# The weighted sum of a chunk in one slot of the schedule in place of four

### What is the reference?

```python
# per layer; HEADS = 12, HEAD = 32, HIDDEN = 384
q, k, v = x @ Wq.T, x @ Wk.T, x @ Wv.T + bv
a = einsum('bnhd,bmhd->bhnm', q, k) * HIDDEN ** -0.5 + bias[:, None]   # bias: 2 * adj, then adj
a = softmax(where(all(a == 0, -1), -inf, a), -1)                        # nan -> 0
o = einsum('bhnm,bmhd->bnhd', a, v).reshape(B, N, HIDDEN)
x = layernorm(x + o @ Wo.T + bo)
```

### Which lines change?

Two constants change, and with them what is derived from them: `PIECE` becomes 8, all 64 matmuls of a chunk's weighted sum stand in slot 11 after the chunk's first one, the turn of the inverse row sums follows them in that slot, `SLOT_INVERSE` goes from 14 to 11 and `SLOT_NORM` from 15 to 12. The 8 value turns of a step go from slots 5 to 12 to slots 3 to 10. The rest of the timetable stays. (The diff also drops 21 blank lines at the head of the file, by which the line numbers of the new kernel are lower.)

```diff
-PIECES = 4
+PIECES = 1
 PIECE = TILES // PIECES
 SLOT_SUM = CHUNK + 3
 SLOT_INVERSE = SLOT_SUM + PIECES - 1
 SLOT_NORM = SLOT_INVERSE + 1
...
-TIMETABLE = {("V", t): [(5 + t, 2)] * 3 for t in range(TILES)}
+TIMETABLE = {("V", t): [(3 + t, 2)] * 3 for t in range(TILES)}
```

### Where does the old version spend its time?

How to read it: one execution, slowest core, us unless ns; L and a number is a source line. 1 busy time by engine, 2 the same in 40 slices (tenths; PEclk the granted TensorE clock), 3 DMA queues, 4 the chain that set the end, 5 groups by cost and what they waited for, 6 DMA issues and landing times.

```text
span 4134.1 us, 91629 instructions
## 1 busy us (share of the span) xinstructions
PE 4064.5 (98%) x31104; PEld 2701.2 (65%) x31104; DVE 3279.0 (79%) x5636; ACT 2962.9 (72%) x5313; POOL 857.9 (21%) x1873
## 2 busy tenths in 40 slices
PE   6999999999999999999999999999999999999998
PEld 3666666666666666666666666666666666666665
DVE  3787878878788787887878888787887888878786
ACT  3776867767677676867768677686776867768675
POOL 1122122221122212222211222121222122211222
PEclk8999999999999999999999999999999999999999
DMA  4332333424234242333423333243332334323331
GB/s 127 85 111 74 105 93 105 120 68 110 81 103 120 69 113 81 102 112 83 119 68 102 105 91 111 74 113 95 94 109 72 107 95 108 110 74 99 94 78 37
DMA packets 268419, 394.55 MB, mean 95 GB/s; under 512 B 61200, under 2 KB 147344, under 8 KB 267920
## 3 DMA queue, kind: packets, MB, share of 16 engines
q1 hardware_dynamic: 259216, 362.07, 32.7%
q0 software_dynamic: 8704, 26.22, 1.8%
HBM read 161.56 MB, written 25.17 MB: 45 GB/s over the span
## 4 chain that ended last, share of the span: by engine, by line
PE 97%; ACT 1%; issue 1%; DVE 1%; SPq 0%; DMA 0%; POOL 0%; DVEq 0%; ACTq 0%; POOLq 0%
PE ps_turn L531 34%; PE ps_out L552 19%; PE ps_scores L519 17%; PE ps_shared L462 12%; PE ps_shared L494 6%; PE ps_shared L482 6%; PE ps_out L503 2%; PE ps_shared L472 1%; SPq L326 0%; ACT probs L631 0%; DMA x_in<-in_x 0%; DVE probs_turned L710 0%; ACT x_turned L614 0%; DMA w_even<-in_weights 0%; ACT probs_turned L640 0%
## 5 line engine op out<-in xcount | busy, mean ns | idle before, releaser
L687 DVE CUSTOM_DVE_ANT_0 probs<-ps_scores,adj_sb,factors 128x1024 f32<-128x1024 f32 x1536 | 1966.7, 1280 | 145.8 <-PE ps_scores L519 116.3
L631 ACT ACTIVATE probs<-probs,neg_max 128x1024 f32<-128x1024 f32 x1536 | 1760.0, 1146 | 116.8 <-DVE neg_max L687 113.4
L531 PEld LDWEIGHTS ps_turn<-ident,probs 128*128 128x128 f32 x12288 | 1385.6, 141 | 537.9 <-issue 378.1
L531 PE MATMUL ps_turn<-ident,probs 128*128 128x128 f32 x12288 | 1628.7, 275 | 9.1 <-ACT probs_turned L640 3.8
L640 ACT ACTIVATE probs_turned<-ps_turn 128x512 f32<-128x512 f32 x1536 | 917.7, 597 | 856.3 <-PE ps_turn L531 840.7
L710 DVE COPY probs_turned<-ps_turn 128x512 f32<-128x512 f32 x1536 | 1055.1, 687 | 463.4 <-PE ps_turn L531 448.5
L519 PE MATMUL ps_scores<-k_stack,q_stack 128*128 128x512 f32 x3072 | 1201.4, 472 | 18.9 <-issue 10.6
L552 PE MATMUL ps_out<-probs_turned,values 128*32 128x256 f32 x12288 | 821.6, 385 | 0.8 <-ACT probs_turned L640 0.8
L519 PEld LDWEIGHTS ps_scores<-k_stack,q_stack 128*128 128x128 f32 x3072 | 498.9, 191 | 166.7 <-issue 81.0
L552 PEld LDWEIGHTS ps_out<-probs_turned,values 128*32 128x32 f32 x12288 | 321.2, 109 | 412.2 <-issue 247.0
L333 POOL TENSOR_TENSOR part_lo<-part_lo,part_hi 128x512 f32<-128x512 f32 x188 | 241.8, 1286 | 1446.4 <-ACT part_hi L610 1274.5
(11 more groups left out here) (39 smaller groups left out, 1603.3 us busy)
## 6 DMA issues: line engine op xcount, KB each, us to landing
adj_sb<-in_adj SPq DMA_DIRECT2D x64, 1024.0 KB, 5.2
k_stack<-part_hi SPq DMA_DIRECT2D x768, 64.0 KB, 2.0
k_stack<-part_lo SPq DMA_DIRECT2D x768, 64.0 KB, 2.0
q_stack<-part_hi SPq DMA_DIRECT2D x760, 64.0 KB, 2.0
q_stack<-part_lo SPq DMA_DIRECT2D x760, 64.0 KB, 2.0
out<-res POOLq DMA_DIRECT2D x126, 192.0 KB, 2.5
x_in<-out SPq DMA_DIRECT2D x66, 192.0 KB, 3.4
x_in<-in_x SPq DMA_DIRECT2D x64, 192.0 KB, 3.3
```

The lines of the kernel that those rows point to most:

```text
L531: last = nc.tensor.transpose(ps_turn[:, half, P * k:P * (k + 1)], probs[:, n % RING, HALF * half + P * k:HALF * half + P * (k + 1)], ident[:])
L631: nc.scalar.activation(probs[:, n % RING, :], probs[:, n % RING, :], ACT.Exp, bias=neg_max[:, c % 2, col:col + 1], scale=-1.0, accum_out=r ...
L687: nc.vector.tensor_tensor_reduce(out=probs[:, n % RING, :], in0=ps_scores[:, n % 2, :], in1=adj_sb[:, qt, :], scale=consts[:, fr.odd, 0:1] ...
```

### How fast was the old version?

| | before |
|---|---|
| time, median of 3 runs (lowest to highest) | 4134.36 us (4133.84 to 4136.85) |
| span of the profiled execution | 4134.1 us |
| TensorE busy | 4064.5 us (98%) |
| VectorE busy | 3279.0 us (79%) |
| ScalarE busy | 2962.9 us (72%) |
| GpSimd busy | 857.9 us (21%) |
| TensorE's share of the chain that ended last | 97% |

### What was expected?

The prediction took TensorE, 98% busy, to bound the kernel: 4134 us plus 264 us lost in chunks less 58 us from saved starts, about 4340; it predicted 4345 us, range 4265 to 4430.

### What happened to the run time?

The edit cost 4.3% of the run time.

| | before | after |
|---|---|---|
| time, median | 4134.19 us | 4311.94 us |
| ratio to before (95% interval) | | 1.0427 (1.0412 to 1.0442) |
| span of the profiled execution | 4134.1 us | 4312.1 us |
| granted TensorE clock, mean | 0.995 | 0.994 |
| TensorE busy | 4064.5 us (98%) | 4036.4 us (94%) |

A forecast was written before the change was run, and what follows sets the result against it.

The forecast's parts named there:

- The change moves TensorE's work and removes none; the freed slots become VectorE's.: In a chunk's three emptied slots TensorE has 1.49 us to do, VectorE 2.05 us, some 2.1 us with hand-overs.
- A chunk loses about 1.5 us, 176 of the 192 chunks do, 264 us in all.: Chunks whose freed slots are not filled by value turns and turned inputs: 176 of 192 lose 1.5 us, 264 us.
- From the end of the sum to the scores after the fourth turn it takes 6.7 us, of which 5.2 us are TensorE's own work.: After the sum, TensorE reaches the next scores in about 6.7 us; four turns and three scores take 5.2 us.
- Normalising falls into a slot that VectorE bounds.: After the sum, VectorE's normalising, 0.4 us, now stands in a slot that VectorE bounds.
- Starting the sum once in place of four times returns 58 us.: One piece starts once, not four times; at 0.1 us a start beyond the matmuls, 58 us return over 192 chunks.
- TensorE's fourth turn waits for VectorE.: After the sum, the fourth turn waits for VectorE's one half moved, three shifts, two more moves and normalising.
- ScalarE's queue during the sum: During the 4.0 us sum, slot 11's exponential and moves queue behind the turn that follows the sum.
- The way to the other side: Starts cost 0.3 us each, 173 us return, and run-ahead hides VectorE's excess: about 3960 us; faster was given 0.08.

### Why was the prediction right?

The prediction was 4345 us (4265 to 4430) and the time is 4311.94 us. The main cause of the slowdown is that three slots in a row were left with only scores and a turn for TensorE, so that VectorE, and behind it ScalarE, set the pace there, while TensorE, which limits the rest of the kernel, stood idle. With two half-size sums the kernel took 4246.43 us when the two emptied slots followed one another and 4110.27 us when each came alone behind a sum, against 4137.2 us with four pieces on the same chip: the same matmuls, 136 us apart by the slots that they stand in.

- *The change moves TensorE's work and removes none; the freed slots become VectorE's.* Right. Matmuls repeated in the freed slots cost 265 us in the four-piece kernel and 85 us in the one-piece kernel, so 180 us of them fell into idle time. VectorE's idle time before its move of a turned half grew by 257 us, from 448.5 to 705.2 us: it starves during the long sum and is the limit after it. (Over all its work VectorE's idle time grew by 223 us; that 257 us are also what the next point finds lost is a coincidence.)
- *A chunk loses about 1.5 us, 176 of the 192 chunks do, 264 us in all.* The total was close, the working behind it partly lucky. The time rose by 178 us while the weighted sums became 79 us shorter, so that 257 us were lost elsewhere. The starts of the scores in the traces, compared chunk by chunk with the kernel in which only the value turns were moved, and with the 0.41 us that a sum became shorter added, show where. The 16 chunks whose freed slots hold value turns lose nothing (they gain 7 us), and the other 176 lose 264 us, but unequally: 62 chunks in which part of a layer norm on VectorE falls into the freed slots lose 151 us, 2.4 us each, and the remaining 114 lose 113 us, 1.0 us each. The first step has no layer norm of a step before it: there the two chunks that would meet it lose 0.9 us each, and in the later steps 2.7 and 1.9 us on average. The forecast had no layer norm in it; no run moved it alone.
- *From the end of the sum to the scores after the fourth turn it takes 6.7 us, of which 5.2 us are TensorE's own work.* In the chunk without a layer norm it took 6.50 us (1024.44 to 1030.94), but not as counted. The count has three shifts of 1.36 us ahead of the fourth turn, where the trace has two; it leaves out the 1.35 us from the end of the sum to the start of VectorE's first move (1025.79), and the two errors cancel. Four turns of 0.85 us and three scores of 0.64 us are 5.3 us, not 5.2, and the turn of the inverse sums, 0.28 us, comes on top, so that 0.9 us are lost there and not 1.5. That the 176 chunks lose 1.5 us on average comes, as far as the traces show, from the layer norms.
- *Normalising falls into a slot that VectorE bounds.* Right, and its price was measured: with the normalising alone put back three slots later the kernel took 4262.1 us, 50 us of the 178 less.
- *Starting the sum once in place of four times returns 58 us.* The mechanism was right and the size too small: 16 matmuls take 1.00 us to the next instruction, 32 take 1.87 and 64 take 3.59, so a start costs 0.13 to 0.14 us, not 0.1, and 79 us return. That is 21 of the 33 us by which the prediction was too high; 7 are the 264 us in place of 257, and 5 were added when the sum of 4340 was stated as 4345.
- *TensorE's fourth turn waits for VectorE.* Right, but not the whole: of the 176 us that turns wait for a move, 62 us are for ScalarE's. After the sum, ScalarE has one move, an exponential and the move of the inverse sums queued ahead of the next move, and the third turn waited 0.32 us for it. The prediction named ScalarE's queue during the sum, but priced only VectorE afterwards.
- *The value slots.* The prediction gave their move no price of its own; with four pieces and only the value turns moved the kernel took 4134.09 us, ratio 0.9995 (0.9985 to 1.0004).
- *The way to the other side: the buffers (two for scores, three for probabilities) let the engines run ahead far enough to hide VectorE's excess, and a start costs 0.3 us, 3960 us in all.* They did not hide it for three empty slots. They do nearly for one at a time: with two half-size sums and an empty slot behind each, the waits before the turns are 36 us in place of 176 us, and the kernel is 0.6% faster than before (ratio 0.9939, 0.9922 to 0.9955). A start costs less than half of what this way needed.

Open is how the 257 us divide among the waits. The view of waits puts 176 us before the turns (5 us before the change) and 12.6 us before the turn of the inverse sums, where GpSimd comes too late in 13 chunks now that this turn is three slots earlier. The turns' own busy time rose by 68 us (1628.7 to 1696.3) at 276 ns a matmul in place of 275, so that their matmuls lie further apart: part of the waiting is counted as busy there. The idle time put down to "issue" before the turns' weight loads rose by 111 us (378.1 to 488.7), but weight loads overlap with matmuls, so that this cannot simply be added.

### What carries over to other kernels?

In a kernel whose engines walk one list of slots, an engine that is the limit on average is not the limit in each slot: judge a move of its work by the slots it leaves behind, by comparing there what each engine still has to do (here 1.49 us on TensorE against 2.05 us on VectorE). Here two buffers for scores and three for probabilities carried the imbalance across one slot, not across two or three, so that two bigger pieces, each with one emptied slot behind it, won 0.6% where one big piece lost 4.3%. Look also at what else the limiting engine has in those slots: 151 of the 257 us lost here fell on the 62 chunks with a layer norm in them. The Trainium skill (Perfetto Trace Analysis, Optimization Strategy) says that interleaving stretches in which different engines are the limit may improve performance; here the runs agree, with 4110.27 us for sums and empty slots in turn against 4246.43 us for the same ones in blocks.

### What did the runs show of the hardware?

A stretch of 16, 32 or 64 matmuls of the weighted sum (32 output rows each, four heads side by side) takes 1.00, 1.87 or 3.59 us: about 54 ns a matmul and some 0.13 us for the stretch as a whole (called a start above), although one matmul's own duration is 379 ns in the trace. The matmuls of the four heads start within about 0.02 us of each other, and the next four 0.216 us later; most of the 0.13 us lies at the end, where the next instruction starts 0.33 us after the last four. The Trainium skill (TensorE: Matmul & The Clock Gate, Part 3) says that small-M matmuls whose outputs lie in different groups of 32 partitions run concurrently; the trace agrees, with these starts in fours.
